# Wider tiles in three 3x3 convolutions: six mixes for four outputs, over four images at once

## The edit

The q, k and v convolutions take four images at once, with six mixes that give four outputs. The matmuls keep 256 columns; there are now 4 sets of four images x 3 convolutions x 3 groups x 6 units x 3 matmuls. Two groups of every convolution are copied by ScalarE (with a scale), GpSimd makes five sums of 256 columns, VectorE four operations. The input mixes are made from a padded copy of the image, and that copy is stored to HBM in rows of 16 elements. Six weight mixes per convolution instead of four are prepared for three convolutions; those of the last convolution are loaded and prepared when the attentions are over. The loop over pairs is unrolled. The dummy matmuls of the first three attentions are redistributed.

```diff
-GROUPS = 6
-CONV_NOW = (0, 0, 0, 0, 0, 0, 0, 0, 0, 0, 0, 0, 0, 3, 0, 3, 0, 3, 0, 3, 0, 3, 1, 2)
-CONV_NEXT = (6, 0, 0, 6, 0, 0, 6, 0, 0, 0, 0, 0, 0, 0, 0, 0, 0, 0, 0, 0, 0, 0, 0, 0)
+GROUPS = 9
+QUAD = 4
+FINE = 6
+CONV_UNITS = ({0: (-1, 42, 48), 3: (-1, 48, 54), 13: (0, 0, 3), 15: (0, 3, 6), 17: (0, 6, 9), 19: (0, 9, 12), 21: (0, 12, 15)},
+              {0: (0, 15, 18), 3: (0, 18, 24), 6: (0, 24, 27), 13: (0, 27, 30), 15: (0, 30, 33), 17: (0, 33, 36),
+               19: (0, 36, 39), 21: (0, 39, 42)})
+UNITS_END = (2, 2, 2, 3, 3)
-BUSY_AHEAD, BUSY_EVEN, BUSY_PAIR_1 = 14, 2, {s: 3 for s in range(13)}
-BUSY_PAIR_0 = {1: 6, 2: 6, 3: 6, 4: 6, **{s: 3 for s in range(5, 16)}, 16: 6, 17: 6, 18: 6, 19: 6}
+BUSY_PAIR = ({s: 3 for s in range(1, 20)}, {s: 2 for s in range(20)}, {s: 2 for s in range(12)})
-UNITS_END = (2, 3, 3, 3, 7)
...
+                for m in range(2):
+                    sp.wait_ge(x3_done, 2 * j + m + 1)
+                    sp.dma_start(out_rows_d[:, 2 * j + m, :, :], x3_pair[:, m, :, :]).then_inc(x3_kept, 16)
...
+            sp.wait_ge(pv_done, 2 * QUADS * PAIRS)
+            sp.dma_start(w3_stage, convs[:, 9 * KC:12 * KC]).then_inc(w3_loaded, 16)
...
+            def pair_sums(k, w, r):
+                pool.wait_ge(mix_copied, 6 * k + 2 * w + r + 1)
+                if r == 0:
+                    after(pool, joined, 3 * k + w)
+                    pool.tensor_tensor(pair_12[:, 0, :], mixed_out[:, 0, :], mixed_out[:, 1, :], ALU.add)
+                    pool.tensor_tensor(pair_12[:, 1, :], mixed_out[:, 0, :], mixed_out[:, 1, :],
+                                       ALU.subtract).then_inc(pair_12_done, 1)
+                else:
+                    pool.tensor_tensor(pair_34[:, 0, :], mixed_out[:, 0, :], mixed_out[:, 1, :], ALU.add)
+                    pool.tensor_tensor(pair_34[:, 1, :], mixed_out[:, 0, :], mixed_out[:, 1, :],
+                                       ALU.subtract).then_inc(pair_34_done, 1)
+                    pool.wait_ge(pair_34_done, 3 * k + w + 1)
+                    pool.tensor_tensor(mixed_out[:, 0, :], pair_12[:, 0, :], pair_34[:, 0, :], ALU.add).then_inc(ends_begun, 1)
...
+            def mix_copy(k, w, r):
+                act.wait_ge(group_done, GROUPS * k + 3 * w + r + 1)
...
+                act.activation(mixed_out.rearrange("p e x -> p (e x)"), bank[conv_bank(k, 3 * w + r)][:, :],
+                               ACT.Copy, scale=(-1.0 / 6, 1.0 / 24)[r]).then_inc(mix_copied, 1)
...
+            split_weights(0)
             qk_high_parts(0, "q")
...
+            def join_middle(k, w):
+                dve.wait_ge(pair_34_done, 3 * k + w + 1)
+                dve.scalar_tensor_tensor(out_rows(k, w, 1), d34, 2.0, d12, ALU.mult, ALU.add)
+                dve.scalar_tensor_tensor(out_rows(k, w, 2), s34, 4.0, s12, ALU.mult, ALU.add)
+                dve.scalar_tensor_tensor(mixed_out[:, 1, :], pair_34[:, 1, :], 8.0, pair_12[:, 1, :], ALU.mult,
+                                         ALU.add).then_inc(middle_done, 1)
...
+            def product(w, dst, g, k):
+                hi, lo = conv_weights(w)
+                mix, row = 2 * (g % 3) + k // KH, k % KH
+                o = mix * KC + row * C
                 hi, lo = hi[:, o:o + C], lo[:, o:o + C]
-                x_hi, x_lo = [t[slot][:, mix, :, row:row + H, :] for t in (win_hi, win_lo)]
-                dst = dst[:, k // KH * HW:(k // KH + 1) * HW]
+                x_hi, x_lo = [t[:, :, mix, row:row + H, :].rearrange("p n (a b) t -> p n a (b t)", b=2) for t in (win_hi, win_lo)]
+                dst = dst[:, k // KH * HW:(k // KH + 1) * HW].rearrange("p (a n y) -> p n a y", n=QUAD, y=GPX)
                 mm(dst, hi, x_hi, start=(row == 0), stop=False)
                 mm(dst, hi, x_lo, start=False, stop=False)
                 return mm(dst, lo, x_hi, start=False, stop=(row == KH - 1))
...
-                        if what == "even" and left:
-                            pe.wait_ge(joined, 3 * cj)
-                            keep_busy(BUSY_EVEN, CONV)
...
-            slots(0, 1, 2)
-            slots(1, 2, 3, 0)
-            pe.wait_ge(w_split, 3)
-            with pe.Fori(4, PAIRS) as i:
-                slots(i - 2, i - 1, i, i - 3)
-            slots(PAIRS - 2, PAIRS - 1, None, PAIRS - 3)
-            slots(PAIRS - 1, None, None, PAIRS - 2)
-            convolve(PAIRS - 1, 0, 4 * UNITS)
-            convolve(PAIRS - 1, 4 * UNITS, 5 * UNITS)
+            for j in range(PAIRS):
+                slots(j, j + 1 if j + 1 < PAIRS else None, j + 2 if j + 2 < PAIRS else None)
+            convolve(QUADS4 - 1, 0, 8 * UNITS)
```

More of the change, by code:

```diff
@@ L73, with conv_at @@
 UNITS = 6
-GROUPS = 6
-CONV_NOW = (0, 0, 0, 0, 0, 0, 0, 0, 0, 0, 0, 0, 0, 3, 0, 3, 0, 3, 0, 3, 0, 3, 1, 2)
-CONV_NEXT = (6, 0, 0, 6, 0, 0, 6, 0, 0, 0, 0, 0, 0, 0, 0, 0, 0, 0, 0, 0, 0, 0, 0, 0)
[L77 to L92, removed]
-BUSY_AHEAD, BUSY_EVEN, BUSY_PAIR_1 = 14, 2, {s: 3 for s in range(13)}
-BUSY_PAIR_0 = {1: 6, 2: 6, 3: 6, 4: 6, **{s: 3 for s in range(5, 16)}, 16: 6, 17: 6, 18: 6, 19: 6}
+GROUPS = 9
+QUAD = 4
+QUADS4 = N // QUAD
+FINE = 6
+WC = FINE * KC
+TW = W // 4
+FIRST_HALF, SECOND_HALF = 0, 1
+CONV_UNITS = ({0: (-1, 42, 48), 3: (-1, 48, 54), 13: (0, 0, 3), 15: (0, 3, 6), 17: (0, 6, 9), 19: (0, 9, 12), 21: (0, 12, 15)},
+              {0: (0, 15, 18), 3: (0, 18, 24), 6: (0, 24, 27), 13: (0, 27, 30), 15: (0, 30, 33), 17: (0, 33, 36),
+               19: (0, 36, 39), 21: (0, 39, 42)})
+CONV_COPY = ({1: (-1, 2, 1), 15: (0, 0, 0), 19: (0, 0, 1)}, {4: (0, 1, 0), 13: (0, 1, 1), 21: (0, 2, 0)})
+CONV_SUMS = ({2: (-1, 2, 1), 16: (0, 0, 0), 20: (0, 0, 1)}, {5: (0, 1, 0), 14: (0, 1, 1), 22: (0, 2, 0)})
+CONV_MIDDLE = ({4: (-1, 2), 22: (0, 0)}, {16: (0, 1)})
+CONV_FINAL = ({5: (-1, 2)}, {1: (0, 0), 18: (0, 1)})
+UNITS_END = (2, 2, 2, 3, 3)
+def conv_at(table, j, s):
+    at = table[j % 2].get(s)
+    if at is None or j // 2 - 1 + at[0] < 0:
+        return None
+    return (j // 2 - 1 + at[0],) + at[1:]
+BUSY_AHEAD, BUSY_EVEN = 14, 2
+BUSY_PAIR = ({s: 3 for s in range(1, 20)}, {s: 2 for s in range(20)}, {s: 2 for s in range(12)})
 BUSY_EARLY = {"xt": 5, "energy": 9, "att0t": 3, "o0": 8, "hid0": 2, "z0": 13, "red": 5}
@@ L189, in program @@
         att0 = sb("att0", [P, 2, C])
-        x_junk = sb("x_junk", [P, 2, HW])
+        x_junk = [t[:, :, :].rearrange("p m c -> p (m c)") for t in (att0, att0_t)]
         hid1 = sb("hid1", [2 * HID1, 1])
@@ L240, in program @@
         h_c = sb("h_c", [P, 2, HW])
[L242 to L249, removed]
+        x3_pad = sb("x3_pad", [P, 2, H, PW])
+        x3_pair = x3_pad[:, :, :, 1:W + 1]
+        windows = sb("windows", [P, QUAD, FINE, H, TW])
+        win_hi = sb("win_hi", [P, QUAD, FINE, H + 2, TW], F32R)
+        win_lo = sb("win_lo", [P, QUAD, FINE, H + 2, TW], F32R)
+        join_buf = sb("join_buf", [P, 3, 2, QUAD * H * TW])
+        mixed_out, pair_12, pair_34 = [join_buf[:, b, :, :] for b in range(3)]
+        w_stage = join_buf[:, :, :, :].rearrange("p b e x -> p (b e x)")[:, 0:TAPS * C]
         qkv3 = [sb(n, [P, N * HW]) for n in ("q3", "k3", "v3")]
@@ L271, in program @@
         y = qkv3[2]
[L272 to L279, removed]
+        norms = h_c[:, :, :].rearrange("p m x -> p (m x)")
+        sum3 = norms[:, 0:4 * N].rearrange("p (b k n) -> p b k n", b=2, k=2)
+        tmv3 = norms[:, 4 * N:6 * N].rearrange("p (k n) -> p k n", k=2)
+        tm3, var3, rstd3, la, lma, lb = [norms[:, b * N:(b + 1) * N] for b in range(6, 12)]
         bank = [ctx.enter_context(nc.psum_tensor(f"bank{n}", [P, 512], F32)) for n in range(8)]
@@ L365, in half3, with conv_bank, win_half, quad_cols @@
             return slice(h * BATCHES // 2 * BATCH, (h + 1) * BATCHES // 2 * BATCH)
[L367 to L375, removed]
-        def conv_weights(w):
-            return (w_hi[:, w, :], w_lo[:, w, :]) if w < 3 else (w3_hi, w3_lo)
-        def win_slot(j):
-            return 1 if isinstance(j, int) and j == PAIRS - 1 else 0
+        def conv_bank(k, g):
+            return ST_BANK[0] if k == QUADS4 - 1 and g % 2 else CONV
+        def conv_weights(w):
+            return w_hi[:, w, :], w_lo[:, w, :]
+        def win_half(j):
+            return slice(2 * (j % 2), 2 * (j % 2) + 2)
+        def quad_cols(k):
+            return slice(k * QUAD * GPX, (k + 1) * QUAD * GPX)
+        def out_rows(k, w, o):
+            return tiled_out(qkv3[w])[:, o, :, quad_cols(k)]
+        def out_ends(k, w):
+            return tiled_out(qkv3[w])[:, 0:4:3, :, quad_cols(k)]
+        def tiled_out(t):
+            return t[:, :].rearrange("p (o a y) -> p o a y", o=4, y=P)
         def parts(table, s, early, late):
@@ L455, in _ @@
             load_weights(1)
+            load_x(3)
             load_weights(2)
[L457 to L460, removed]
+            for i in range(4, PAIRS):
+                store_x3(i - 4)
                 load_x(i)
-                store_x3(i - 3)
-            for j in (PAIRS - 3, PAIRS - 2, PAIRS - 1):
```

(145 more changed lines are left out.)

331 lines of the change are left out of this document (178 added, 153 removed).

## The computation

```python
def _L3_conv_ref(x, Wq, Wk, Wv, Wc, gamma, beta):
    def conv3x3(x, w):
        return jax.lax.conv_general_dilated(x, w, (1, 1), [(1, 1), (1, 1)], dimension_numbers=DN)
    C = x.shape[1]
    q = conv3x3(x, Wq)
    k = conv3x3(x, Wk)
    v = conv3x3(x, Wv)
    att = jnp.einsum('nchw,mchw->nmhw', q, k) / jnp.sqrt(jnp.float32(C))
    att = jax.nn.softmax(att, axis=1)
    virt = jnp.einsum('nmhw,mchw->nchw', att, v)
    mu = jnp.mean(virt, axis=(1, 2, 3), keepdims=True)
    var = jnp.var(virt, axis=(1, 2, 3), keepdims=True)
    virt = (virt - mu) * jax.lax.rsqrt(var + 1e-05)
    virt = virt * gamma[None, :, None, None] + beta[None, :, None, None]
    virt = jax.nn.relu(virt)
    virt = conv3x3(virt, Wc)
    return x + virt

x = _L0_conv_ref(x, ...)   # channel attention and gate
x = _L1_conv_ref(x, ...)   # depthwise conv, Fourier attention, gate
x = _L2_conv_ref(x, ...)   # group norm, 8 heads over 256 pixels, projection
x = _L3_conv_ref(x, ...)
```

## Baseline

| what | value |
|---|---|
| time, median of 3 | 500.45 us (500.01 to 500.76) |
| the profiled execution, its own time | 500.94 us |
| span of its trace | 499.2 us |
| PE matmul busy | 470.8 us (94%) |
| DVE busy | 344.5 us (69%) |
| ACT busy | 249.1 us (50%) |
| POOL busy | 126.2 us (25%) |
| share of PE in the chain that ended last | 71% |
| mean granted TensorE clock | 0.979 of 2.4 GHz |

### Its profile

How to read it: one execution, slowest core, us unless ns; L and a number is a source line. 1 busy time by engine, 2 the same in 40 slices (tenths; PEclk the granted TensorE clock), 3 DMA queues, 4 the chain that set the end, 5 groups by cost and what they waited for, 6 DMA issues and landing times.

```text
span 499.2 us, 10552 instructions
## 1 busy us (share of the span) xinstructions
PE 470.8 (94%) x3790; PEld 378.3 (76%) x3790; DVE 344.5 (69%) x890; ACT 249.1 (50%) x590; POOL 126.2 (25%) x154
## 2 busy tenths in 40 slices
PE   7999999999999999999999999989988999998896
PEld 6877775776687777768776877777675789898895
DVE  1448578877787787787777877876484342776895
ACT  3424756646546455555546464554524431294551
POOL 6022443474021112211310211121010011332662
PEclk9999999899999999999999999999995899998999
DMA  7100012030010001000100000000000000005112
GB/s 269 46 22 2 1 49 91 1 91 23 1 42 23 1 0 42 21 0 0 42 21 0 21 0 0 2 22 3 1 21 1 1 22 2 1 1 168 43 49 79
DMA packets 10640, 15.28 MB, mean 31 GB/s; under 512 B 625, under 2 KB 8945, under 8 KB 10481
## 3 DMA queue, kind: packets, MB, share of 16 engines
q1 hardware_dynamic: 10608, 14.86, 9.1%
HBM read 10.66 MB, written 4.19 MB: 30 GB/s over the span
## 4 chain that ended last, share of the span: by engine, by line
PE 71%; DVE 13%; ACT 6%; issue 4%; POOL 3%; DMA 1%; DVEq 0%; SPq 0%; ACTq 0%; POOLq 0%
PE bank L1228 10%; PE bank L1230 8%; PE bank L1229 8%; PE bank L1341 5%; PE bank L1424 5%; PE bank L1373 4%; PE bank L1398 4%; PE bank L1235 3%; PE bank L1396 2%; PE bank L1452 2%; PE bank L1245 2%; PE bank L1439 2%; DVE nmax L1003 1%; PE bank L1411 1%; PE bank L1257 1%
## 5 line engine op out<-in xcount | busy, mean ns | idle before, releaser
L1228 PE MATMUL bank<-win,w_hi 128*128 128x256 f32 x384 | 117.4, 306 | 2.8 <-POOL win L588 1.2
L1229 PE MATMUL bank<-win,w_hi 128*128 128x256 f32 x384 | 108.8, 283 | 0.0
L1230 PE MATMUL bank<-win,w_lo 128*128 128x256 f32 x384 | 108.8, 283 | 0.0
L747 ACT ACTIVATE prob<-bank 128x512 f32<-128x512 f32 x128 | 69.5, 596 | 67.0 <-PE bank L1396 66.3
L1003 DVE TENSOR_REDUCE nmax<-bank 128x2 f32<-128x512 f32 x128 | 84.8, 686 | 23.1 <-PE bank L1373 22.6
L1228 PEld LDWEIGHTS bank<-win,w_hi 128*128 128x128 f32 x384 | 73.0, 190 | 9.9 <-DVE win L1032 2.1
L1229 PEld LDWEIGHTS bank<-win,w_hi 128*128 128x128 f32 x384 | 73.4, 191 | 0.4
L1230 PEld LDWEIGHTS bank<-win,w_lo 128*128 128x128 f32 x384 | 73.2, 191 | 0.0
L536 POOL TENSOR_TENSOR first<-first 128x256 f32<-128x256 f32 x24 | 17.7, 737 | 152.1 <-ACT first L639 152.1
L1235 PE MATMUL bank<-ones_r 128*128 128x256 f32 x276 | 49.5, 316 | 1.1 <-DVE ones_r L852 1.1
L1398 PE MATMUL bank<-qk 32*128 32x256 f32 x256 | 40.7, 334 | 7.2 <-ACT prob L747 5.7
(11 more groups left out here) (240 smaller groups left out, 897.9 us busy)
## 6 DMA issues: line engine op xcount, KB each, us to landing
w_stage<-convs SPq DMA_DIRECT2D x4, 576.0 KB, 3.9
x_t<-x_px SPq DMA_DIRECT2D x8, 256.0 KB, 3.0
x_in<-x SPq DMA_DIRECT2D x8, 256.0 KB, 2.7
out<-x_pair SPq DMA_DIRECT2D x8, 256.0 KB, 2.2
q<-out SPq DMA_DIRECT2D x1, 2048.0 KB, 8.1
out<-v SPq DMA_DIRECT2D x8, 256.0 KB, 2.1
cst<-small SPq DMA_DIRECT2D x1, 1712.0 KB, 9.3
cst<-small SPq DMA_DIRECT2D x1, 253.5 KB, 3.7
```

The costliest lines, as they stand in the source:

```text
L747: act.activation(prob[:, x // 4 % 2, x % 4, :, :], bank[ST_BANK[x % 2]][:, :], ACT.Exp, scale=L2_SCALE).then_inc(st_exp, 1)
L1228: mm(dst, hi, x_hi, start=(row == 0), stop=False)
L1229: mm(dst, hi, x_lo, start=False, stop=False)
L1230: return mm(dst, lo, x_hi, start=False, stop=(row == KH - 1))
```

## Forecast, written ahead of the run

The prediction took TensorE to bound the kernel in the middle pairs, busy 54.97 of 56 us. Its terms, 26 - 5 - 2 - 3 + 1 = 17 us less, gave 483.5 us, 8 times in 10 between 474 and 496.

## Measured

Change in run time: +9.2%.

The changed kernel takes 547.85 us (median of 10 executions, 544.13 to 554.11) against 500.87 us before (500.01 to 505.28); the ratio is 1.0919, 95% interval 1.0874 to 1.0963. It is slower by 47 us where 17 us less were predicted. The profiled execution took 545.24 us, its trace spans 543.4 us.

What follows compares the result with a forecast made beforehand.

Steps and rivals of the forecast that it cites:

- TensorE sets the pairs, and 216 matmuls fewer are worth 24 to 26 us: Middle pairs: TensorE, busy 54.97 of 56 us, is the bound; 216 matmuls fewer at 0.111 to 0.119 us save 24 to 26 us.
- VectorE's work per pair stays about the same, so only 5 us turn into waits: In the pairs, about 3 us shorter, VectorE comes nearer to a bound; 5 us of the gain lost over six pairs.
- GpSimd's sums are off the path because it is busy only 9.12 of 56 us: Over the span GpSimd's sums grow from 24 to 60 at 737 ns, some 27 us, costing nothing on the path.
- The clock might fall in each of the later pairs, then about 505 us: Strongest rival: less convolution between slots, clock at 0.51 for about 8 us in six later pairs, 4 us lost each; slower 0.11.
- About 3 us at the end: Last pair: fewer units fill its gaps (12 for 18) and the last window waits, costing about 3 us.
- 2.5 us at the start, from ScalarE's weight split: Ahead of the first queries: first weight split on ScalarE, three times a 768-column piece at 839 ns, costs 2.5 us at most.
- Unrolling returns 1 to 2 us: Loop over pairs: unrolling it should return 1 to 2 us, counted as 1 in the sum.

## Afterwards

### Why the prediction was wrong

**TensorE sets the pairs, and 216 matmuls fewer are worth 24 to 26 us.** Right in kind, too high in size. Leaving as many matmuls out of the kernel before, with nothing added, brought it from 502.1 to 484.87 us (480.25 to 490.31): 17 us. Measured from there, what the change added and moved cost 63 us.

**VectorE's work per pair stays about the same, so only 5 us turn into waits.** This is the step that failed. The sum was about right (35.5 us in the fifth pair before, 37.5 after), the place was not looked at. Before the change a pair's windows (the mixes of the input that the convolutions read) were two pieces of about 1 us on VectorE, in slots 3 and 10. The change puts five operations for both images in slot 7, directly ahead of the joined maximum (the row maxima brought together for the softmax), behind which TensorE begins the next scores. TensorE's matmuls waited 16.4 us in all there, 1.4 us before the change; in the fifth pair TensorE sat idle 3.41 us at that point. With the five operations moved one slot on, behind the joined maximum, the kernel took 530.74 us instead of 547.85.

**GpSimd's sums are off the path because it is busy only 9.12 of 56 us.** This failed too: that GpSimd is mostly idle does not keep its operations from lengthening those of VectorE beside them. The windows' block takes 2.4 us with GpSimd at rest for most of it and 4.8 us with GpSimd at work; one operation of 0.37 us takes 1.98 us beside a GpSimd subtraction of 1.94 us. The sums grew about as counted (28 us), but GpSimd's busy time grew by 50 us (126.2 to 176.2): the weight mixes and the windows' low parts, that subtraction among them, were not counted. Cutting GpSimd's sums and subtractions short in three of four sets of images, and nothing else, brought 9.5 us; on top of moving the block it brought 11.3 us. The cut also shortens VectorE's waits for the sums, so these figures are for both effects together.

**The clock might fall in each of the later pairs, then about 505 us.** The fall came, at more than its price, but not for the reason that was named, less convolution between the slots: leaving 216 matmuls out alone kept the mean clock at 0.983. The clock was near 1.0 in the pairs before; after the change it falls once per pair, to 0.50 for several microseconds, and its mean goes from 0.979 to 0.899. That the gap ahead of the joined maximum has a part in it was shown with 240 dummy matmuls put into it: the mean clock rose to 0.964 and the kernel took 540.74 us, 7 us less in spite of 28.6 us more work. It is not the only gap: with the block moved behind the joined maximum the clock still fell in most pairs (mean 0.922). The estimate of 4 us for each of six pairs priced the clock and left out the wait itself.

**The main cause, outright.** The window block ahead of the joined maximum, stretched by GpSimd's operations beside it, holds TensorE up in most pairs, and the halved clock then makes the rest of the pair longer. Moving that block one slot on, behind the joined maximum, brought 547.85 to 530.74 us; cutting GpSimd's part as well brought it to 519.40 us. That is 28.5 of the 47 us. The second part is no longer the wait for the joined maximum: in the traces about 6 us of it lie in the seven pairs and 5 us behind the last value projection. Moving the block did not free TensorE altogether, since it now stands ahead of the next row maximum, for which TensorE's matmuls waited 11.9 us instead of 5.8.

**About 3 us at the end.** Too low. From the last projection of the last attention to the first scores over images it takes 28.8 us after the change and 14.9 us before. Of these 13.9 us, 5.0 are units that stand alone there, 51 instead of 37 (14 x 3 x 0.119 us); 4.8 are TensorE's wait for the last window, 5.80 us instead of 1.04; 1.6 are two waits for a join (1.13 and 0.52 us) that were not there before. The rest, 2.5 us, about fits the clock of 0.52 behind the long wait, where 22 matmuls took 4.58 us. With GpSimd's sums and subtractions cut short the stretch took 23.5 us, the wait for the last window 3.1 us, and the waits for a join were gone. VectorE's timeline there:

```profile
436.25 0.42 DVE L1169 SCALAR_TENSOR_TENSOR v<-join_buf 128x256 f32<-128x256 f32 x1 [2.13 <-POOL join_buf L601]
...
437.81 0.41 DVE L1128 TENSOR_TENSOR x_pad<-bank,x_res 128x256 f32<-128x256 f32 x1
438.25 0.42 DVE L1140 TENSOR_TENSOR o<-x_pad 128x256 f32<-128x256 f32 x1
438.71 1.80 DVE L1143 SCALAR_TENSOR_TENSOR windows<-o 128x64 f32<-128x64 f32 x1
440.43 0.26 DVE L1144 SCALAR_TENSOR_TENSOR windows<-o 128x64 f32<-128x64 f32 x1
...
442.35 1.02 DVE L1161 TENSOR_TENSOR win_lo<-windows,win_hi 128x384 fp32r<-128x384 f32 x2
```

The last image's windows stand behind a join that waits 2.13 us for GpSimd's sums, and one of their operations on 64 columns then takes 1.80 us beside GpSimd's subtraction. Both could be read from the changed kernel and were not in the sum.

**2.5 us at the start, from ScalarE's weight split.** Too low, and the place was another. Up to the first value projection the trace of the changed kernel is 3.9 us longer; the traces of its variants, with the same instructions up to there, are 4.7 to 8.8 us longer. VectorE's four depthwise taps there, in the changed kernel:

```profile
40.87 4.95 DVE L1006 SCALAR_TENSOR_TENSOR even<-red,cst,even 128x256 f32<-128x256 f32 x4
```

and in the kernel before:

```profile
39.54 2.11 DVE L899 SCALAR_TENSOR_TENSOR even<-red,cst,even 128x256 f32<-128x256 f32 x4
```

In the changed kernel GpSimd subtracts the first weights' low parts just then:

```profile
41.26 3.76 POOL L532 TENSOR_TENSOR w_lo<-v,w_hi 128x768 fp32r<-128x768 f32 x2 [2.18 <-ACT w_hi L701]
```

TensorE waits 2.58 us behind the taps, and its clock is at 0.53 from 48 to 56 us. That the subtraction stretches the taps is read from these rows; no run took it away.

**Unrolling returns 1 to 2 us.** No run separates it.

**What stays open.** With the block moved and GpSimd cut in three sets, 18 us over the kernel before remain in the trace: 5.8 at the start, 6.5 in the first four pairs, in which GpSimd's part was hardly cut, and 7.4 after the last value projection; the pairs in between are 1.8 us shorter than before the change. How much of the first two is GpSimd's weight preparation was not tried. Why the gain seen in the kernel before with fewer matmuls does not appear in these last pairs, no run settles; moving four units of convolution into the bare slots did not bring it (534.22 us), nor did dummies in one slot beside the moved block (533.12 us). A place for the block where no wait of TensorE stands behind it was not tried.

### What to carry to other kernels

When a change shortens the busiest engine, ask of every operation that it adds or moves which wait it now stands in front of; the same microseconds on a partly idle engine are free in one slot and cost the busiest engine a gap in the next. A gap on TensorE is to be priced twice where the clock falls behind it as it did here, as the wait and as the matmuls at half the clock. And work moved to GpSimd is not free because GpSimd is idle: look at which VectorE operations run beside it, and whether one of them is on the path.

### What the runs showed of the hardware that was not expected

The clock falls without a long wait. In the fourth pair TensorE's wait for the joined maximum was 1.71 us and its busy time 5.70 of 8 us, and the next 8 us had a clock of 0.57:

```profile
204.00:212.00 8.00, 5.70 (x50) 4.54 (x48) 6.93 (x14) 2.63 (x9) 2.89 (x4) 1.00 0.23 49
212.00:220.00 8.00, 8.00 (x45) 5.24 (x42) 4.54 (x12) 4.03 (x12) 1.27 (x1) 0.57 0.13 36
```

The granted clock has two levels in these traces, 1.00 (2.4 GHz) and 0.50 (1.2 GHz); values between are means over a stretch. The Trainium skill (TensorE: Matmul & The Clock Gate, "What's actually happening") says the same of its levels, and that the lower one is the state at rest which activity lifts; the fall within the wait of 5.80 us behind the last pair agrees.

VectorE and GpSimd hold each other up by whole operations: on VectorE 64 columns took 1.80 us beside a GpSimd operation of 1.80 us, and 0.26 us right after it. On GpSimd, L575 took 0.79 us in the fifth pair, where it began under VectorE's L1140, and the same operation took 0.40 us in the mean before the change.
